# Two transposing transfers moved behind the last load, with the orders of all engines laid out anew

## The edit

The four loads of the second ctx matrix that stood behind or between the transposing transfers of tiles 4 and 5 are issued ahead of both. The calls on the five engines are put in another order. The helper functions get a constant TURNED, equal to HEAD here, and a function for the waits of the product's own banks; with TURNED at 4 no further tile is turned by TensorE, and the waits are the same as before, given apart for each half. The work itself is unchanged. The core of the diff (ScalarE, VectorE and TensorE cut to the stretches around tiles 3 to 7):

```diff
@@ SyncE
             load_ctx(0, 0)
+            load_x(2)
             load_ctx(0, 1)
-            load_x(2)
...
             load_w()
-            load_b()
             load_x(5)
             load_ctx(1, 0)
+            load_ctx(1, 1)
+            load_b()
             load_x(6)
-            load_ctx(1, 1)
+            load_x(7)
             load_ctx(1, 2)
             load_ctx(1, 3)
-            load_x(7)
-            transpose_a1(4)
             load_ctx(1, 4)
             load_ctx(1, 5)
             load_ctx(1, 6)
+            load_ctx(1, 7)
+            transpose_a1(4)
             transpose_a1(5)
-            load_ctx(1, 7)
             store(0)
             transpose_a1(6)
             transpose_high(3)
+            transpose_low(3)
             transpose_a1(7)
-            transpose_low(3)
+            store(1)
             transpose_high(4)
-            store(1)
             transpose_low(4)
@@ GpSimd
             quantise_ctx(0, 7)
-            take_offset(3)
             fold_w()
             newton(4)
+            take_offset(3)
             centre_w()
             quantise_ctx(1, 0)
             newton(5)
-            low_part_of_b()
             quantise_ctx(1, 1)
             quantise_ctx(1, 2)
-            newton(6)
+            low_part_of_b()
             quantise_ctx(1, 3)
             quantise_ctx(1, 4)
+            newton(6)
             quantise_ctx(1, 5)
             quantise_ctx(1, 6)
             quantise_ctx(1, 7)
+            scale_x2(3)
             newton(7)
             take_offset(4)
+            low_part_of_x2(3)
+            scale_x2(4)
             take_offset(5)
             take_offset(6)
-            scale_x2(3)
-            low_part_of_x2(3)
-            scale_x2(4)
             low_part_of_x2(4)
-            take_offset(7)
@@ ScalarE
+            high_part_of_w()
+            copy_whT(2)
+            square(4)
             quantise(7)
-            square(4)
+            root2(4)
             centre(7)
-            root2(4)
-            copy_whT(2)
@@ VectorE
+            finish(1, 0)
+            mean_square2(3)
             scales_of_w()
...
+            scale2(3)
...
+            low_part_of_w()
+            mean_square2(4)
@@ TensorE
+            def own_banks(t, h):
+                if t == HEAD:
+                    pe.wait_ge(joined, 2 * 2 + h + 1)
+                    pe.wait_ge(x2T_ready, 2 * len([u for u in WHOLE if u < 2]) + h + 1)
+                else:
+                    pe.wait_ge(res_ready[0], h + 1)
...
-                    if t == HEAD:
-                        pe.wait_ge(joined, 6)
-                        pe.wait_ge(x2T_ready, 2 * len([u for u in WHOLE if u < 3]))
-                    else:
-                        pe.wait_ge(res_ready[0], 2)
+                    own_banks(t, 0)
+                    own_banks(t, 1)
...
+            logits(2, 0)
+            transpose_wh(1)
             lora(0, 0)
+            lora(0, 1)
+            logits(2, 1)
+            lora(1, 0)
             block_product(4, 0)
...
             half_product(6, 0, 0)
+            logits_high(3)
             half_product(6, 0, 1)
-            transpose_wh(2)
+            lora(2, 0)
             half_product(6, 1, 0)
-            logits_high(3)
             half_product(6, 1, 1)
-            lora(2, 0)
+            logits_low(3)
             half_product(7, 0, 0)
+            lora(2, 1)
             half_product(7, 0, 1)
-            logits_low(3)
-            lora(2, 1)
+            transpose_wh(3)
             half_product(7, 1, 0)
```

More of the change, by code:

```diff
@@ L36, in build @@
     HEAD = 4
+    TURNED = 4
     SPLIT = (3, 4, 5, 6)
@@ L138, in build, with a1_turned @@
         WSUM = 1
-        def a1_turned(h):
-            return banks[6 + h][:, 0:256].bitcast(F16)
+        def a1_turned(t, h):
+            return banks[6 + h if t < HEAD else MAIN[t][h]][:, 0:256].bitcast(F16)
         def numbers_too(b):
@@ L209, in transpose_a1 @@
             def transpose_a1(t):
-                sp.wait_ge(a1_ready, t - HEAD + 1)
+                sp.wait_ge(a1_ready, t - TURNED + 1)
                 sp.dma_start_transpose(a1T[:, t, :, :], a1[:, t % 2, :]).then_inc(a1T_landed[t], 16)
@@ L315, in take_offset @@
             def take_offset(t):
-                if t < HEAD:
+                if t < TURNED:
                     pool.wait_ge(a1_sum_ready, t + 1)
                 else:
-                    pool.wait_ge(a1_ready, t - HEAD + 1)
+                    pool.wait_ge(a1_ready, t - TURNED + 1)
                 ts(offset[:, t:t + 1], a1_sum[:, t:t + 1], neg_kf1, neg_s12z2, ALU.add, ALU.mult).then_inc(offset_ready, 1)
@@ L381, in _ @@
             quantise_ctx(0, 1)
+            take_offset(0)
             quantise_ctx(0, 2)
-            take_offset(0)
             quantise_ctx(0, 3)
@@ L387, in _ @@
             quantise_ctx(0, 5)
+            take_offset(2)
             quantise_ctx(0, 6)
-            take_offset(2)
             quantise_ctx(0, 7)
-            take_offset(3)
             fold_w()
             newton(4)
+            take_offset(3)
             centre_w()
@@ L422, in _ @@
             add(5, 1)
+            take_offset(7)
             add(6, 0)
@@ L439, in quantise_half @@
                     act.wait_ge(fixed_ready, 1)
-                nc.scalar.activation(low_bytes(q1[:, t, H * h:H * h + H]), x_half(t, h), ACT.Identity,
+                if t >= HEAD:
+                    act.wait_ge((t1_low, t1_high)[h], t - HEAD + 1)
+                    act.wait_ge(a1_sum_ready, t - HEAD + 1)
+                nc.scalar.activation(low_bytes(q1[:, t % HEAD, H * h:H * h + H]), x_half(t, h), ACT.Identity,
                                      scale=scale1[:, t:t + 1], bias=shift1[:, t:t + 1]).then_inc(q1_ready, 1)
@@ L444, in evict_a1T @@
                 act.wait_ge(t1_high, t + 1)
-                nc.scalar.activation(a1T[:, t, 4:8, :].rearrange("p k m -> p (k m)"), a1_turned(1), ACT.Identity,
+                nc.scalar.activation(a1T[:, t, 4:8, :].rearrange("p k m -> p (k m)"), a1_turned(t, 1), ACT.Identity,
                                      bias=neg_lift1).then_inc(a1T_high, 1)
@@ L451, in row_sum @@
                     act.wait_ge(a1_sum_ready, t)
-                nc.scalar.activation(unread1[:, :], q1[:, t, :], ACT.Identity, bias=neg_lift1,
+                nc.scalar.activation(unread1[:, :], q1[:, t % HEAD, :], ACT.Identity, bias=neg_lift1,
                                      accum_out=a1_sum[:, t:t + 1]).then_inc(a1_sum_ready, 1)
@@ L460, in centre @@
             def centre(t):
-                act.wait_ge(q1_byte_ready, t - HEAD + 1)
-                if t >= HEAD + 2:
+                act.wait_ge(q1_byte_ready, t - TURNED + 1)
+                if t >= TURNED + 2:
                     act.wait_ge(a1T_landed[t - 2], 16)
@@ L544, in _ @@
             row_sum(0)
+            quantise_half(1, 0)
             evict_a1T(0)
-            quantise_half(1, 0)
             quantise_half(1, 1)
@@ L549, in _ @@
             row_sum(1)
-            evict_a1T(1)
             quantise_half(2, 0)
             quantise_half(2, 1)
+            evict_a1T(1)
             root(3)
             row_sum(2)
+            quantise_half(3, 0)
             evict_a1T(2)
-            quantise_half(3, 0)
             quantise_half(3, 1)
@@ L561, in _ @@
             root(4)
-            high_part_of_b()
+            square(0)
+            mean_of_w()
+            quantise(4)
             copy_x2T(0, 0)
-            mean_of_w()
-            square(0)
-            quantise(4)
+            root(5)
             copy_x2T(0, 1)
-            root(5)
+            square(1)
             copy_x2T(1, 0)
             centre(4)
+            high_part_of_b()
             copy_x2T(1, 1)
-            square(1)
+            copy_x2T(2, 0)
             quantise(5)
             copy_whT(0)
-            copy_x2T(2, 0)
+            square(2)
+            copy_whT(1)
             root(6)
@@ L578, in _ @@
             centre(5)
-            square(2)
-            high_part_of_w()
             square(3)
             quantise(6)
-            root(7)
             root2(3)
             centre(6)
-            copy_whT(1)
             high_part_of_x2(3)
+            root(7)
+            high_part_of_w()
+            copy_whT(2)
+            square(4)
             quantise(7)
-            square(4)
+            root2(4)
             centre(7)
-            root2(4)
-            copy_whT(2)
             high_part_of_x2(4)
@@ L597, in _ @@
             square(6)
+            copy_whT(3)
             root2(6)
-            copy_whT(3)
             high_part_of_x2(6)
+            square(7)
             copy_whT(4)
             copy_x2T(7, 0)
-            square(7)
             take(4, 0)
             copy_whT(5)
+            copy_x2T(7, 1)
             take(4, 1)
             take(5, 0)
-            copy_x2T(7, 1)
+            take(5, 1)
             copy_whT(6)
-            take(5, 1)
             take(6, 0)
@@ L674, in evict_a1T @@
                 dve.wait_ge(t1_low, t + 1)
```

(156 more changed lines are left out.)

## The computation

```python
def fake_quant(x, s, z):
    q = clip(round(x / s + z), 0, 255)
    return (q - z) * s

# x: (2, 512, 1024) f32, ctx: (2, 1024, 1024) f32
x = x + matmul(fake_quant(layernorm(x), s1, z1), fake_quant(ctx, s2, z2))

y = layernorm(x)
logits = einsum('bsd,ed->bse', y, route_w)          # 8 experts
topk_v, topk_idx = top_k(logits, 1)
route_weight = one_hot(topk_idx[..., 0], 8) * topk_v
h = einsum('bsd,erd->bser', y, A)                   # rank 16 each
x = x + einsum('bser,eor->bso', route_weight[..., None] * h, Bw)
```

## Where the time went without the edit

| what | value |
|---|---|
| measured time | 80.63 us (80.59 to 80.88) |
| the profiled execution's own time | 81.49 us |
| its span | 79.7 us |
| TensorE busy | 69.2 us (87%) |
| GpSimd busy | 60.6 us (76%) |
| VectorE busy | 59.1 us (74%) |
| ScalarE busy | 56.5 us (71%) |
| loads of the second ctx matrix issued last | three from 32.22 us, the last at 37.95 us |
| weights `wT` landed, GpSimd goes on | 22.71 us |
| tile 6's `newton` on GpSimd, first step to the next work | 36.71 to 38.20 us |
| median landing of the eight split transfers | 3.6 us |
| last TensorE wait before the final low-rank product | 0.68 us, ended at 73.97 us |

### One profiled run, no edit

The page is one execution under the profiler, slowest core; times in us unless marked ns, Lnnn a source line. Parts: engine busy times, 40 slices in busy tenths (PEclk is TensorE's granted clock), DMA queues, the critical chain, the costliest instruction groups (busy, mean ns, idle before and its releaser), DMA issues.

```text
span 79.7 us, 1496 instructions
## 1 busy us (share of the span) xinstructions
PE 69.2 (87%) x439; PEld 43.1 (54%) x439; DVE 59.1 (74%) x216; ACT 56.5 (71%) x98; POOL 60.6 (76%) x84
## 2 busy tenths in 40 slices
PE   4999595999798999988999999995999999997800
PEld 1343233445345669975774354652658988794500
DVE  4388997894699979649999999987298895335430
ACT  4993999999768997999589299869142097545200
POOL 6972839599769898998999999999939404948900
PEclk9999999999999999999999999999999999999998
DMA  0699999999999997979996436297995999060775
GB/s 1 190 346 415 419 413 419 415 405 417 410 415 403 413 405 310 94 213 413 303 331 263 83 56 124 52 153 168 319 213 183 244 213 310 8 263 0 315 272 203
DMA packets 18152, 21.11 MB, mean 265 GB/s; under 512 B 13408, under 2 KB 13408, under 8 KB 18144
## 3 DMA queue, kind: packets, MB, share of 16 engines
q1 hardware_dynamic: 18000, 21.01, 82.9%
q10 hardware_dynamic: 144, 0.00, 0.1%
HBM read 13.67 MB, written 4.19 MB: 224 GB/s over the span
## 4 chain that ended last, share of the span: by engine, by line
PE 26%; POOL 25%; DMA 24%; SPq 8%; issue 6%; ACT 3%; DVE 2%; POOLq 0%; DVEq 0%; ACTq 0%
DMA wT<-in_down_dram 18%; POOL q L303 11%; DMA a1T<-a 6%; PE bank L891 6%; SPq L197 5%; PE bank L988 4%; PE bank L1016 4%; POOL wT L331 3%; POOL b_lo L352 3%; PE bank L1018 3%; PE bank L1017 3%; SPq L194 2%; PE bank L995 2%; PE bank L976 2%; POOL ln L309 2%
## 5 line engine op out<-in xcount | busy, mean ns | idle before, releaser
L891 PE MATMUL bank<-q,a1T 128*128 128x512 f16 x128 | 31.8, 380 | 2.3 <-POOL q L303 1.1
L303 POOL TENSOR_SCALAR q<-ctx_f,fixed,given 128x1024 uint8<-128x1024 f32 x16 | 19.1, 1205 | 4.0 <-DMA ctx_f<-in_ctx_dram 3.8
L891 PEld LDWEIGHTS bank<-q,a1T 128*128 128x128 f16 x128 | 11.3, 98 | 15.0 <-issue 2.4
L637 DVE BATCH_NORM_STATS2 stats<-x_all 128x6 f32<-128x512 f32 x16 | 10.6, 685 | 2.6 <-DMA x_all<-in_x_dram 2.6
L682 DVE SCALAR_TENSOR_TENSOR x_all<-bank,fixed,x_all 128x512 f32<-128x512 f32 x16 | 11.6, 740 | 0.4 <-PE bank L891 0.4
L348 POOL TENSOR_TENSOR x_all<-ctx_f,x_all 128x512 f32<-128x512 f32 x6 | 7.6, 1280 | 5.6 <-ACT ctx_f L520 5.5
L480 ACT ACTIVATE unread<-x_all,ln 128x1024 bf16<-128x1024 f32 x8 | 9.2, 1145 | 1.1 <-DVE ln L691 1.1
L1016 PE MATMUL bank<-b_hi,whT_hi 128*128 128x512 f32 x16 | 7.8, 485 | 1.6 <-DVE whT_lo L748 1.6
L1023 PE MATMUL bank<-warm 128*128 128x512 f16 x29 | 8.1, 434 | 1.2 <-DVE warm L756 1.2
L344 POOL TENSOR_TENSOR ctx_f<-bT,ctx_f 128x1024 f16<-128x1024 f32 x4 | 8.6, 2138 | 0.4
L976 PEld LDWEIGHTS bank<-wT,x2T 128*128 128x128 f32 x64 | 8.4, 190 | 0.7
(11 more groups left out here) (115 smaller groups left out, 132.7 us busy)
## 6 DMA issues: line engine op xcount, KB each, us to landing
ctx_f<-in_ctx_dram SPq DMA_DIRECT2D x16, 512.0 KB, 9.4
x_all<-in_x_dram SPq DMA_DIRECT2D x7, 512.0 KB, 13.3
out_dram<-x_all SPq DMA_DIRECT2D x6, 512.0 KB, 2.9
out_dram<-x_all SPq DMA_DIRECT2D x4, 256.0 KB, 2.2
wT<-in_down_dram SPq DMA_DIRECT2D x1, 544.0 KB, 14.7
x_all<-in_x_dram SPq DMA_DIRECT2D x2, 256.0 KB, 3.8
bT<-in_up_dram SPq DMA_DIRECT2D x1, 512.0 KB, 15.4
ctx_f<-ctx_f SPq DMA_TRANSPOSE x8, 3.6
```

The source lines that it names most:

```text
L303: ts(low_bytes(q2[:, k, :]), ctx_f[:, n, :], r_s2, g_z2, ALU.mult, ALU.add).then_inc(q2_ready, 1)
L637: mark(nc.vector.bn_stats(stats[:, 6 * h:6 * h + 6], x_half(t, h)))
L891: return nc.tensor.matmul(banks[MAIN[t][h]][:, :], a1T[:, t, k, :], q2[:, k, H * h:H * h + H], start=(k == 0), stop=(k == K - 1))
```

## Expected

Tile 7's transfer landing and TensorE's remaining work set the end: 44.07 + 0.33 + 1.13 + 1.49 + 0.33 + 2.14 + 1.33 = 50.82 us, landing 0.70 later; with 0.47 us done earlier, net 0.23 to 1.20 later. Forecast 80.9 us, range 79.3 to 82.2.

## Measured

Change in run time: +1.0%.

The changed kernel takes 81.91 us (median; 81.18 to 82.36), the kernel before 81.04 us (80.59 to 82.01) measured beside it. The ratio is 1.0102, with a 95% interval of 1.0077 to 1.0127: it is slower by about 0.9 us. A ratio leaves out the runs that took over 1.5% more than the fastest of the same kernel, a median counts them all. The profiled execution took 82.13 us, its span is 80.3 us; the one of before took 81.49 us, so the profiles show 0.64 us of the 0.87 between the medians. GpSimd (60.7 us busy, before 60.6) has the work that it had before, and TensorE (69.7, before 69.2) too but for the warm-up products at its start (9.0, before 8.1), so the time is in the waits.

A forecast was written before the change was run, and what follows sets the result against it.

The forecast's parts named there:

- The path: GpSimd's work to tile 7's steps, ScalarE, tile 7's transposing transfer, then TensorE nearly without a gap to the end.
- the way to the other side: Tile 7's transfer lands in the split transfers' 3.6 us, 0.28 us earlier, less 0.47 of work: 79.2 us; faster 0.36.
- the last wait of 0.68 us: A wait that the forecast of 79.2 us took to be filled.
- the likelier case: Tile 7's steps on GpSimd take 1.49 us, as tile 6's did: landing 0.70 us later, net 0.23 later.
- the other: Tile 7's steps on GpSimd take 2.46 us, as before: landing 1.67 us later, net 1.20 later.
- The landing: Tile 7's transfer, issued at 50.82 us, lands at 55.40, 0.70 later than before.
- tile 7's steps: Tile 7's normalisation steps on GpSimd, put at 1.49 us like tile 6's, or 2.46 as before.
- the subtraction: GpSimd's subtraction for the low half of tile 3, after tile 7's steps and an offset: 2.14 us.
- The offset of tile 4: The GpSimd offset after tile 7's steps and before the subtraction, put at 0.33 us.
- The issue of the low half: Issuing the low half of tile 3 on the queue, ahead of tile 7's transfer: 1.33 us.
- the transfer: Tile 7's transposing transfer, from issue to landing: 4.58 us.
- The loads ahead of the transfers remove little: Sending the last four loads before the transfer holding the queue until 30.86 us removes little: GpSimd waited for none.

## Review

### Why the prediction was right in direction and short in size

**The main cause.** The changed kernel is slower because tile 7's transposing transfer was put behind the low half of tile 3 on the queue, and TensorE waits for tile 7. Its data were ready at 50.63 us, but it was issued at 52.93, behind a transfer whose data came at 50.77; TensorE went on with tile 7 at 56.11 us, before at 54.75. This queue order, with the low logits of tile 3 moved ahead of tile 7's product to suit it, was put into the kernel before and nothing else with it: it took 1.31% more (0.95 to 1.68), and the whole change, measured beside it, 1.28% (0.88 to 1.69). With the queue order alone the kernel before took 2.2% more (1.3 to 3.2). With tile 7's transfer ahead again in the changed kernel, and the low logits and the turn of tile 3 behind as much of its product as before, 0.44% (0.08 to 0.81) was left of the 1.28%.

**The path was named rightly, for a later landing.** The prediction said that the end is set by the landing of tile 7's transfer and by the TensorE work left then, and that the transfer now stands behind the low half of tile 3. Both held: 56.11 us to the start of tile 7 and 18.45 us from there to the last low-rank product, against 54.75 and 19.22. For an earlier landing it did not hold. With the order around tile 7 put back in the changed kernel, TensorE started tile 7 at 54.07 us, 0.68 us earlier than in the kernel before, and the last low-rank product began at 74.00 against 73.97; TensorE then waited 0.43 us for the high half of tile 4, and the chain went through that tile's low half, which landed at 60.74. So the way to the other side that the prediction called strongest, a transfer that lands 0.28 us earlier and a time of 79.2 us, has no support here; nor was the last wait of 0.68 us ever filled, for it stands in the profiles of both kernels and of all the variants.

**The size was short: terms of the sum that nearly cancelled.** The forecast was 0.23 us later for the likelier case, 1.20 for the other; the last product came 0.59 us later in the profiles, and the time 0.87 us. (Of the 1.0 us between the forecast 80.9 and the measured 81.91 us, 0.4 is that the kernel before took 81.04 us over its 23 runs, and not the 80.63 of the first three.) The landing was put at 55.40 and came at 56.07 (52.93 + 3.14). The scaling (1.2 us with its gap), tile 7's steps (1.49) and the subtraction (2.1) were about as forecast. The offset of tile 4 was taken at 0.33 us and took 1.4. The issue of the low half was taken at 1.33 us and took 2.1. Against these, the transfer was taken at 4.58 us and took 3.14. So +1.1, +0.8 and -1.4 us, with 0.2 of small gaps: that the landing was forecast within 0.7 us is partly luck. Why the issue was longer and the transfer shorter is not shown.

**Why the offset was long.** GpSimd's offset, 128 x 1 elements, ran from 47.20 to 48.66 while VectorE had this instruction of the weights' low part (VectorE's timeline of the changed kernel, and behind it of the kernel before):

```profile
47.24 1.28 DVE L731 SCALAR_TENSOR_TENSOR w_split<-wT,w_scale,w_split 128x1024 f16<-128x1024 f32 x1
...
42.93 2.25 DVE L725 SCALAR_TENSOR_TENSOR w_split<-wT,w_scale,w_split 128x1024 f16<-128x1024 f32 x1
```

In the changed kernel it ended at 48.52, 0.14 us before the offset. In the kernel before it ended at 45.18, and the first step of tile 7 beside it took 1.17 us, to 45.24, where the same step of tile 6 took 0.19. The prediction saw the 1.17 us in its rows and took it for a chance that might not come back. The stall moved to another small GpSimd instruction. The Trainium skill, page "SBUF — State Buffer", section "SBUF: two separate sides", says that a VectorE instruction with two SBUF inputs and a GpSimd instruction that reads SBUF exclude each other for the whole instruction. Both traces agree with it, with those ends 0.06 and 0.14 us apart. No run took the VectorE instruction away, but in two it stood elsewhere and the long instruction went with it. With the four loads moved alone it ended at 46.32, and the last of tile 7's steps took 1.24 us, to 46.53, where it takes 0.34 otherwise:

```profile
45.04 1.28 DVE L725 SCALAR_TENSOR_TENSOR w_split<-wT,w_scale,w_split 128x1024 f16<-128x1024 f32 x1
...
45.29 1.24 POOL L313 TENSOR_SCALAR shift<-scale,ln,given 128x1 f32<-128x1 f32 x1
```

With only the part around tile 7 in the kernel before it ran from 41.95 to 44.09, beside ctx blocks: four of them took 5.79 us, before 4.75, and all of tile 7's steps were short.

**"The loads ahead of the transfers remove little" was right only as the orders stand.** The prediction looked at GpSimd, which waits for none of the four blocks, and left out the transfers that are now behind the loads. Moving those four loads alone, in the kernel before, took 6.0% more (4.8 to 7.1): tile 4's transfer landed 9.3 us after its issue, and TensorE stood 4.04 us. In the changed kernel the landing took 8.3 us, but there low-rank products and logits of tiles 0 to 2 fill the time, and TensorE starts tile 4 at 40.54 us, about when the transfer lands, with no wait for it in the list. Put back between the loads, the transfers cost the changed kernel some 1.8 us (83.70 against 81.87 us), since tile 5 is centred later there and holds up the last load. So the move is no gain or loss by itself: each order of the engines fits its own order of the queue. TensorE has done the same work, up to tile 6's products and the low-rank product beside them, at 53.97 us in the changed kernel (52.07 + 1.90) and at 53.82 before (54.75 less the 0.93 of idling), so the late start of the second product is not where the time went.

**What stays open.** About 0.4% is left with tile 7 put back. TensorE then waits 0.43 us for the high half of tile 4, and its last low-rank product begins at 74.00 us, with 73.97 in the profile of before. That half has its data by 51.8 us in both, but goes out at 54.66 us there and at 52.78 in the kernel before; 0.6 us of the difference is the store of tile 1, which the change put ahead of it on the queue. That tile 4's transfers, or this store, are the rest was not tried.

### What to carry to other kernels

An engine that issues transfers in a fixed order makes each one wait for the data of all ahead of it: ask of every swap on such a queue when the data of both are ready, and put the one that the bound engine waits for first (here 50.63 against 50.77 us: 0.14 us apart, and TensorE went on at 56.11 us, or at 54.18 with the two swapped). Getting that one earlier still need not help: the next transfer in line may set the end then. An order found for all engines at once has parts that hold each other up; take one out alone and it shows a price (here 6.0% and 2.2%) that it does not have in the whole. A slow small instruction beside a large one of another engine need not be a chance: look for what ran beside it, and expect the stall to move to whatever stands there next, as it did in four of the orders here.

### What the runs showed of the hardware

A transposing transfer issued while the moved loads were on their way landed late: 8.3 us after its issue in the changed kernel and 9.3 with the loads moved alone, against 3.0 to 5.0 us for tiles 4 to 7 in the kernel before. The Trainium skill, page "DMA: Bandwidth & Descriptors", section "Two DMAs through the same engine are not ordered", says that within one queue of one DMA engine descriptors start in order but are pipelined. The late landings agree with that; that the transfer went behind the loads, and not beside them at a smaller share, is not shown by itself.

TensorE's clock fell where it had stood. With the four loads moved alone it idled for 4.04 us, and the granted clock from 40 to 42 us was 0.53 of full speed, near the lower level of 1.2 GHz; from 44 us it was full again. An fp32 low-rank product of 512 columns took 0.99 us at the lower clock, and 0.58 us in that place of the kernel before. That adds to the 4 us of waiting in the run.
